# A five-layer gated graph network on eight cores: two loads change places with a third, and VectorE's first operations are put in another order

## The chip, the cores and the metric

The kernel runs on all 8 cores of one Trainium2 chip. The 32 graphs are split, 4 to each core, and every core runs the same program on its own graphs with no exchange. The metric is device time in microseconds, that of the slowest core; lower is better. A core has five engines, each of which works through its own list of instructions in order: TensorE (PE, with its weight loads as PEld), VectorE (DVE), ScalarE (ACT), GpSimd (POOL) and SyncE (SP), which here only issues DMAs and waits for them.

## The reference

Per graph there are 256 nodes with 128 features, an adjacency of 256 x 256 zeros and ones (1.6% ones) and a node mask. Cut to what matters:

```
h = relu(layernorm(x))                      # per node, no affine part
for l in range(5):
    m   = h @ weight[l]
    agg = A^T m                             # A = (adj != 0)
    r   = sigmoid(agg W_ir + b_ir + h W_hr + b_hr)
    z   = sigmoid(agg W_iz + b_iz + h W_hz + b_hz)
    n   = tanh(agg W_in + b_in + r * (h W_hn + b_hn))
    h   = (1 - z) * n + z * h
x = x + h * mask
h = relu(layernorm(x))
x = x + D^-1/2 adj D^-1/2 (h @ W_conv) + bias   # D = row sums of adj + 1e-5
```

## The kernel before

One pair of layer and graph is a unit k (k = 4 * layer + graph), 20 in all. A tile [128, 256] holds a whole graph, either with the nodes on the partitions (two blocks of 128 nodes side by side) or, after a transpose, with the features there. Each fp32 operand of a matmul is split into a high part, rounded to fp32r, and a low part, the rest; a product is made of three matmuls (high by high, low by high, high by low). The weights of message and input are multiplied together once per layer (unite, into u_hi and u_lo), so that aggregation comes first and one product gives all gates.

The first layer has a prologue of its own. Per graph c:

- VectorE: stats1(c) and moments1(c) take mean and variance of x(c), add_eps(c) adds the epsilon to the variance, norm1(c) (graphs 0 and 1 only) writes h0 = (x - mean) * inv. Graphs 2 and 3 are normed by ScalarE instead; for them negate_mean(c) is made too.
- GpSimd: root1(c) raises the variance to the power -1/2, once add_eps(c) is there; for graphs 2 and 3 shift1_of(c) multiplies that by the negated mean.
- ScalarE: norm1(2) and norm1(3) (L380) wait for shift1_of; first_n_hi(c) makes the high part of the h0 with nodes on the partitions, t_high(c) that of the transposed one.
- VectorE: first_n_lo(c) and t_low(c) make the low parts, edges(c) (L508) turns the loaded adj(c) into the fp32r tile of zeros and ones.
- TensorE: flip(c) transposes h0, gather_hi(c) and gather_lo(c) aggregate over the edges into ps_p, r_h, z_h and hn are the products with h, r_hi, r_lo, z_p and new_p those with the aggregate p, and unite(0) (L191) multiplies the two weights that w_first holds. ScalarE's u_high(0) (L375) and VectorE's u_low(0) (L516) split what unite(0) makes; p_high(c) and p_low(c) do so for the aggregate.

Some waits behind the prologue matter here. r_h(k) waits for r_done of the unit before, z_h(k) for z_done, hn(k) for rhn_done, since these results share one bank each (ps_r, ps_z, ps_hn). gather_hi(c) waits for edges(c), r_hi(0) for u_hi(0) and u_lo(0), and flip(2) for ScalarE's norm1(2). TensorE runs 12 + 4 + 1 pairs of warm-up matmuls on a tile of ones around the first products.

The orders are written out by hand, one list per engine, and nothing reorders them. SP's loads go through one queue in this order: x(0), w_recur, x(1), x(2), adj(0), w_first, adj(1), x(3), adj(2), w_rest, adj(3), w_tail, and then the four transposed adjacencies, each split over 16 DMA engines. ScalarE's list begins

```
v_high(); first_n_hi(0); t_high(0); u_high(0); p_high(0); first_n_hi(1); t_high(1); norm1(2)
reset_gate(0); first_n_hi(2); update_gate(0); p_high(1); t_high(2); sum_adj(0, 1); norm1(3)
```

and GpSimd's `root1(0); v_low(); root1(1); root1(2); shift1_of(2); join_h(0); join_h(1); root1(3); shift1_of(3)`. Neither is touched by the change.

Of the kernel before, what the change touches and what calls it, by code (L numbers as in the profile page):

```python
# [8 lines left out]
def build(nc, x, adj, adj_t, w_first, w_recur, w_rest, w_tail, out, L):  # L9
# [17 lines left out]
    def graph(k):  # L27
        return k % B
# [5 lines left out]
    with ctx:  # L34
# [12 lines left out]
        def by_graph(name):  # L47
# [6 lines left out]
        wf = sb("wf", [P, W3 + P])  # L54
# [41 lines left out]
        in_first, in_recur, in_rest, in_tail, stored = (  # L96
            sem(n) for n in ("in_first", "in_recur", "in_rest", "in_tail", "stored"))
# [36 lines left out]
        @block.sync  # L134
        def _(sp):

            def load_x(c):
                sp.dma_start(xs[c][:], x[c]).then_inc(in_x[c], 16)

            def load_adj(c):  # L140
                sp.dma_start(adjs[c][:], adj[c]).then_inc(in_adj[c], 16)

            def load_adj_t(c):
                sp.dma_start(adjts[c][:], adj_t[c]).then_inc(in_adj_t[c], 16)

            load_x(0)
            sp.dma_start(wr[:], w_recur).then_inc(in_recur, 16)
            load_x(1)
            load_x(2)
            load_adj(0)  # L150
            sp.dma_start(wf[:], w_first).then_inc(in_first, 16)
            load_adj(1)
            load_x(3)
            load_adj(2)
            sp.dma_start(wm[:], w_rest).then_inc(in_rest, 16)
            load_adj(3)
            sp.dma_start(wt[:], w_tail).then_inc(in_tail, 16)
            load_adj_t(0)
            load_adj_t(1)
            load_adj_t(2)  # L160
            load_adj_t(3)
            for c in (0, 1, 2, 3):
                if c < 2:
                    sp.wait_ge(y_by_pool[c], 1)
                else:
                    sp.wait_ge(y_by_dve[c], 1)
                sp.dma_start(out[c], y[c][:]).then_inc(stored, 16)
            sp.wait_ge(stored, 16 * B)

        @block.tensor  # L170
        def _(pe):
# [21 lines left out]
            def flip(k):  # L193

                c = graph(k)
                if layer(k) == 0:
                    pe.wait_ge(ident_done, 1)
                    if c in BY_SCALAR:
                        pe.wait_ge(h0_by_act[c], 1)
                    else:  # L200
                        pe.wait_ge(norm1_by_dve[c], H0)
                else:
                    pe.wait_ge(h_done, k - B + 1)
                if k - 1 in unite_after:
                    pe.wait_ge(u_lo_done, unite_after.index(k - 1) + 1)
                elif k:
                    pe.wait_ge(t_lo, k)
                src = h[c] if layer(k) else h0[c]
                for t in range(K):
                    last = nc.tensor.transpose(tile(ps_t, t), tile(src, t), ident[:])  # L210
                last.then_inc(t_ready, 1)

            def gather_hi(k):
                c = graph(k)
                if layer(k) == 0:
                    pe.wait_ge(nhi_first, c + 1)
                    pe.wait_ge(edge_done[c], 1)
                else:
                    pe.wait_ge(t_hi, k + 1)
                if k >= 2:  # L220
                    pe.wait_ge(p_lo_done, k - 1)
                for i in range(K):
                    nc.tensor.matmul(ps_p[k % 2][:, 0:N], tile(n_hi[c], i), edge[c][:, i * N:(i + 1) * N],  # L223
                                     start=(i == 0), stop=False)

            def gather_lo(k):
                c = graph(k)
                if layer(k) == 0:
                    pe.wait_ge(nlo_first, c + 1)
                else:  # L230
                    pe.wait_ge(t_lo, k + 1)
                for i in range(K):
                    last = nc.tensor.matmul(ps_p[k % 2][:, 0:N], tile(n_lo[c], i), edge[c][:, i * N:(i + 1) * N],  # L233
                                            start=False, stop=(i == K - 1))
                last.then_inc(p_ready, 1)
# [33 lines left out]
            def hn(k):  # L269
                h_split(k)  # L270
                if k:
                    pe.wait_ge(rhn_done, k)
                gate_h(ps_hn, 2, k, True).then_inc(hn_ready, 1)

            def r_h(k):
                h_split(k)
                if k:
                    pe.wait_ge(r_done, k)
                gate_h(ps_r, 0, k, False)

            def r_hi(k):
                gate_p_hi(ps_r, 0, k, False)

            def r_lo(k):
                gate_p_lo(ps_r, 0, k).then_inc(r_ready, 1)
# [7 lines left out]
            def z_p(k):  # L293
                gate_p_hi(ps_z, 1, k, False)
                gate_p_lo(ps_z, 1, k).then_inc(z_ready, 1)

            def new_p(k):
                if k >= 2:
                    pe.wait_ge(h_done, k - 1)
                gate_p_hi(ps_in[k % 2], 2, k, True)  # L300
                gate_p_lo(ps_in[k % 2], 2, k).then_inc(in_ready, 1)
# [35 lines left out]

            pe.wait_ge(warm_ready, 1)
            warm_up(12); flip(0); warm_up(4); z_h(0); r_h(0); warm_up(1); unite(0); gather_hi(0); gather_lo(0)
            flip(1); hn(0); gather_hi(1); r_hi(0); r_lo(0); z_p(0); new_p(0); flip(2); gather_lo(1); r_h(1)  # L340
            z_h(1); r_hi(1); gather_hi(2); hn(1); r_lo(1); z_p(1); new_p(1); flip(3); gather_lo(2); r_h(2)
            gather_hi(3); hn(2); r_hi(2); unite(1); z_h(2); r_lo(2); gather_lo(3); z_p(2); new_p(2); r_h(3)
            flip(4); r_hi(3); hn(3); r_lo(3); z_h(3); gather_hi(4); z_p(3); flip(5); gather_lo(4); r_h(4)
# [134 lines left out]
        def _(dve):  # L478

            def stats1(c):  # L480
                dve.wait_ge(in_x[c], 16)
                for t in range(K):
                    nc.vector.bn_stats(st1[c][:, t, :], tile(xs[c], t)).then_inc(norm1_by_dve[c], 1)

            def moments1(c):
                for t in range(K):
                    dve.wait_ge(norm1_by_dve[c], t + 1)
                    nc.vector.bn_aggr(mv1[c][:, 0:2, t], st1[c][:, t, :]).then_inc(norm1_by_dve[c], 1)

            def add_eps(c):  # L490
                dve.wait_ge(const_done, 3)
                dve.wait_ge(norm1_by_dve[c], MOMENTS1)
                nc.vector.tensor_tensor(ve1[c][:], mv1[c][:, 1, :], eps[:, 0:K], ALU.add).then_inc(norm1_by_dve[c], 1)

            def negate_mean(c):
                dve.wait_ge(norm1_by_dve[c], MOMENTS1)
                nc.vector.tensor_scalar(minus_mean1[c][:], mv1[c][:, 0, :], -1.0, None, ALU.mult).then_inc(norm1_by_dve[c], 1)

            def norm1(c):
                dve.wait_ge(inv1_done[c], 1)  # L500
                for t in range(K):
                    last = nc.vector.tensor_scalar(tile(h0[c], t), tile(xs[c], t), mv1[c][:, 0, t:t + 1],
                                                   inv1[c][:, t:t + 1], ALU.subtract, ALU.mult)
                last.then_inc(norm1_by_dve[c], 1)

            def edges(c):
                dve.wait_ge(in_adj[c], 16)
                nc.vector.tensor_scalar(edge[c][:], adjs[c][:], 0.0, None, ALU.not_equal).then_inc(edge_done[c], 1)  # L508
# [10 lines left out]
            def first_n_lo(c):  # L519
                dve.wait_ge(nhi_first, c + 1)  # L520
                nc.vector.scalar_tensor_tensor(n_lo[c][:], h0[c][:], 0.0, n_hi[c][:].bitcast(F32),
                                               ALU.max, ALU.subtract).then_inc(nlo_first, 1)

            def t_low(k):
                c = graph(k)
                dve.wait_ge(t_hi, k + 1)
                if layer(k) == 0:
                    nc.vector.scalar_tensor_tensor(h_lo[c][:], ps_t[:, 0:N], 0.0, h_hi[c][:].bitcast(F32),
                                                   ALU.max, ALU.subtract).then_inc(t_lo, 1)
                else:  # L530
                    nc.vector.tensor_tensor(n_lo[c][:], ps_t[:, 0:N], n_hi[c][:].bitcast(F32),  # L531
                                            ALU.subtract).then_inc(t_lo, 1)
# [83 lines left out]

            nc.vector.memset(warm[:], 1.0).then_inc(warm_ready, 1)  # L617
            stats1(0); moments1(0); add_eps(0); bias_rz(); norm1(0); stats1(1); moments1(1); add_eps(1)
            t_low(0); stats1(2); first_n_lo(0); moments1(2); edges(0); add_eps(2); negate_mean(2); norm1(1)
            edges(1); u_low(0); p_low(0); stats1(3); t_low(1); first_n_lo(1); moments1(3); add_eps(3); edges(2)  # L620
            negate_mean(3); reset_h(0); p_low(1); t_low(2); first_n_lo(2); edges(3); reset_h(1); add_in(0)
            t_low(3); first_n_lo(3); p_low(2); new_part(0); new_h(0); add_in(1); u_low(1); reset_h(2); p_low(3)
            new_part(1); t_low(4); new_h(1); reset_h(3); add_in(2); t_low(5); p_low(4); new_part(2); new_h(2)
# [130 lines left out]
```

## Time and profile before

| | |
|---|---|
| median of 3 runs | 83.63 us (83.46 to 83.78) |
| profiled execution | 83.66 us |
| span of its slowest core (4) | 81.9 us; the 8 cores 80.3 to 81.9 us |
| TensorE matmul busy | 75.8 us (93% of the span), 578 instructions |
| TensorE weight loads | 72.3 us (88%) |
| VectorE | 63.2 us (77%), 200 instructions |
| ScalarE | 58.0 us (71%), 163 instructions |
| GpSimd | 43.8 us (53%), 68 instructions |
| mean granted TensorE clock | 0.996 to 1.000 on the cores |

The page divides the span into 40 slices and prints the busy tenths of each engine. TensorE has nines in nearly all of them from the second slice on; of the first ones part is warm-up. All loads run in the first 16 us. Times of single instructions are microseconds from the start of the span of the core named.

### The profile page before, as it was taken

Reading aid. Unit: us, or ns where it says so; the run is one execution under the profiler, and the core shown is the slowest. Engines: PE = TensorE matmul, PEld = TensorE weight load, DVE = VectorE, ACT = ScalarE, POOL = GpSimd, SP = SyncE. Lnnn points to the kernel's source line nnn. Section 1 sums busy time; section 2 is a strip of 40 time slices with the busy share of each in tenths; the row PEclk is TensorE's granted clock in tenths of the full one; section 3 lists DMA queues with packets and bytes.
Section 4 is the critical chain, followed back from the end, with each engine's and each line's share of the span. In section 5 each row is a group of like instructions: output and inputs, shape, how many; then the busy total and the mean of one; then the engine's idle time right before and its main releaser. Section 6 shows DMA issues by size and latency. Waiting matters only on the chain.

```text
span 81.9 us, 1905 instructions; the slowest of 8 cores (80.3 to 81.9 us)
## 1 busy us (share of the span) xinstructions
PE 75.8 (93%) x578; PEld 72.3 (88%) x578; DVE 63.2 (77%) x200; ACT 58.0 (71%) x163; POOL 43.8 (53%) x68
## 2 busy tenths in 40 slices
PE   4999499999999999999999999999999999879960
PEld 4998379999989999989999999999999999767840
DVE  0449669999879897779878778788788999997150
ACT  6032079978799899968879896697889636468910
POOL 3047265773742937415582459364838127998330
PEclk9999999999999999999999999999999999999998
DMA  0958999300000000000000000000000000000033
GB/s 22 174 154 271 327 318 332 136 8 4 0 4 0 0 0 8 4 0 0 0 0 8 0 0 0 0 0 4 0 8 0 0 0 0 8 0 0 0 127 129
DMA packets 2889, 4.19 MB, mean 51 GB/s; under 512 B 320, under 2 KB 1600, under 8 KB 2880
## 3 DMA queue, kind: packets, MB, share of 16 engines
q1 hardware_dynamic: 2880, 4.07, 16.3%
q8 instruction: 5, 0.08, 0.4%
q14 instruction: 4, 0.03, 0.1%
HBM read 3.55 MB, written 0.52 MB: 50 GB/s over the span
## 4 chain that ended last, share of the span: by engine, by line
PE 70%; DVE 10%; DMA 8%; issue 4%; SPq 3%; ACT 2%; DVEq 0%
DMA wf<-w_first 8%; PE ps_p L223 5%; PE ps_p L233 5%; PE ps_t L210 5%; PE ps_p L323 5%; PE ps_t L191 3%; PE ps_r L252 2%; PE ps_r L262 2%; PE ps_r L253 2%; PE ps_in L267 2%; PE ps_z L262 2%; PE ps_z L267 2%; PE ps_r L263 2%; PE ps_r L251 2%; PE ps_z L263 2%
## 5 line engine op out<-in xcount | busy, mean ns | idle before, releaser
L687 POOL TENSOR_TENSOR zh<-z_g,h 128x256 f32<-128x256 f32 x20 | 14.9, 747 | 14.9 <-ACT z_g L417 14.9
L680 POOL TENSOR_TENSOR h_lo<-h,h_hi 128x256 fp32r<-128x256 f32 x16 | 11.8, 739 | 8.8 <-ACT h_hi L405 8.8
L417 ACT ACTIVATE z_g<-ps_z,b_rz 128x256 f32<-128x256 f32 x20 | 9.5, 476 | 3.1 <-PE ps_z L267 2.8
L557 DVE SCALAR_TENSOR_TENSOR ps_in<-z_g,ps_in 128x256 f32<-128x256 f32 x20 | 8.5, 424 | 3.0 <-ACT ps_in L422 2.6
L544 DVE SCALAR_TENSOR_TENSOR rhn<-ps_hn,wr,r_g 128x256 f32<-128x256 f32 x20 | 9.6, 480 | 1.5 <-ACT r_g L411 0.8
L411 ACT ACTIVATE r_g<-ps_r,b_rz 128x256 f32<-128x256 f32 x20 | 9.5, 473 | 1.6 <-PE ps_r L267 1.5
L422 ACT ACTIVATE ps_in<-ps_in,wr 128x256 f32<-128x256 f32 x20 | 9.0, 448 | 1.6 <-DVE ps_in L551 1.4
L551 DVE TENSOR_TENSOR ps_in<-ps_in,rhn 128x256 f32<-128x256 f32 x20 | 8.5, 427 | 0.9 <-PE ps_in L267 0.6
L233 PE MATMUL ps_p<-edge,n_lo 128*128 128x256 f32 x40 | 9.0, 307 | 0.0
L223 PE MATMUL ps_p<-edge,n_hi 128*128 128x256 f32 x40 | 8.7, 300 | 0.2 <-ACT n_hi L389 0.2
L563 DVE TENSOR_TENSOR h<-zh,ps_in 128x256 f32<-128x256 f32 x20 | 8.2, 411 | 0.2
L537 DVE TENSOR_TENSOR p_lo<-ps_p,p_hi 128x256 fp32r<-128x256 f32 x20 | 8.3, 415 | 0.0
L397 ACT ACTIVATE n_hi<-ps_t 128x256 fp32r<-128x256 f32 x16 | 6.2, 386 | 2.5 <-PE ps_t L210 2.1
L531 DVE TENSOR_TENSOR n_lo<-ps_t,n_hi 128x256 fp32r<-128x256 f32 x16 | 6.7, 420 | 1.5 <-ACT n_hi L397 1.5
L401 ACT ACTIVATE p_hi<-ps_p 128x256 fp32r<-128x256 f32 x20 | 7.7, 383 | 0.3 <-PE ps_p L233 0.2
L176 PE MATMUL ps_p<-warm 128*128 128x128 f32 x34 | 6.8, 377 | 1.1 <-DVE warm L617 1.1
L210 PE MATMUL ps_t<-ident,h 128*128 128x128 f32 x40 | 7.6, 272 | 0.0
L176 PEld LDWEIGHTS ps_p<-warm 128*128 128x128 f32 x34 | 6.4, 289 | 1.1 <-DVE warm L617 1.1
L223 PEld LDWEIGHTS ps_p<-edge,n_hi 128*128 128x128 f32 x40 | 6.3, 188 | 0.9 <-ACT n_hi L389 0.4
L233 PEld LDWEIGHTS ps_p<-edge,n_lo 128*128 128x128 f32 x40 | 6.2, 189 | 0.5
L405 ACT ACTIVATE h_hi<-h 128x256 fp32r<-128x256 f32 x16 | 6.6, 413 | 0.0
L251 PE MATMUL ps_z<-h_hi,v_hi 128*128 128x256 f32 x20 | 6.3, 314 | 0.1
(111 smaller groups left out, 254.2 us busy)
## 6 DMA issues: line engine op xcount, KB each, us to landing
adjs<-adj SPq DMA_DIRECT2D x4, 256.0 KB, 7.0
adjts<-adj_t SPq DMA_DIRECT2D x4, 256.0 KB, 7.9
xs<-x SPq DMA_DIRECT2D x4, 128.0 KB, 4.0
out<-y SPq DMA_DIRECT2D x4, 128.0 KB, 1.9
wf<-w_first SPq DMA_DIRECT2D x1, 256.0 KB, 6.8
wm<-w_rest SPq DMA_DIRECT2D x1, 256.0 KB, 7.2
wt<-w_tail SPq DMA_DIRECT2D x1, 196.0 KB, 8.0
wr<-w_recur SPq DMA_DIRECT2D x1, 195.0 KB, 4.0
```

What stands on the lines that cost most here:

```text
L176: nc.tensor.matmul(ps_p[0][:, 0:P], warm[:], warm[:], start=True, stop=True)
L210: last = nc.tensor.transpose(tile(ps_t, t), tile(src, t), ident[:])
L223: nc.tensor.matmul(ps_p[k % 2][:, 0:N], tile(n_hi[c], i), edge[c][:, i * N:(i + 1) * N], start=(i == 0), stop=False)
L233: last = nc.tensor.matmul(ps_p[k % 2][:, 0:N], tile(n_lo[c], i), edge[c][:, i * N:(i + 1) * N], start=False, stop=(i == K - 1))
L411: nc.scalar.activation(r_g[graph(k)][:], ps_r[:, 0:N], ACT.Sigmoid, bias=b_rz[:, 0:1]).then_inc(r_done, 1)
L417: nc.scalar.activation(z_g[graph(k)][:], ps_z[:, 0:N], ACT.Sigmoid, bias=b_rz[:, 1:2]).then_inc(z_done, 1)
L422: nc.scalar.activation(a, a, ACT.Tanh, bias=b_ih[:, 2:3]).then_inc(n_done, 1)
L544: nc.vector.scalar_tensor_tensor(rhn[c][:], ps_hn[:, 0:N], b_hh[:, 2:3], r_g[c][:], ALU.add, ALU.mult).then_inc(rhn_done, 1)
L551: nc.vector.tensor_tensor(a, a, rhn[graph(k)][:], ALU.add).then_inc(cand_done, 1)
L557: nc.vector.scalar_tensor_tensor(a, z_g[graph(k)][:], 1.0, a, ALU.subtract, ALU.mult).then_inc(zn_done, 1)
L680: nc.gpsimd.tensor_tensor(h_lo[c][:], h[c][:], h_hi[c][:].bitcast(F32), ALU.subtract).then_inc(h_lo_done, 1)
L687: nc.gpsimd.tensor_tensor(zh[c][:], z_g[c][:], h[c][:], ALU.mult).then_inc(zh_done, 1)
```

## The change

Three lists are put in another order; no operation is added, dropped or changed. On SP, w_first and adj(0) are issued ahead of x(2) and no longer behind it, and w_first is ahead of adj(0). On TensorE, gather_hi(1) goes behind r_hi(0) and r_lo(0). On VectorE, first_n_lo(0), norm1(1) and edges(0) go ahead of stats1(2) and moments1(2), u_low(0) goes between moments1(2) and add_eps(2), and negate_mean(2) and edges(1) follow, then p_low(0).

```diff
             load_x(1)
+            sp.dma_start(wf[:], w_first).then_inc(in_first, 16)
+            load_adj(0)
             load_x(2)
-            load_adj(0)
-            sp.dma_start(wf[:], w_first).then_inc(in_first, 16)
             load_adj(1)
...
-            flip(1); hn(0); gather_hi(1); r_hi(0); r_lo(0); z_p(0); new_p(0); flip(2); gather_lo(1); r_h(1)
+            flip(1); hn(0); r_hi(0); r_lo(0); gather_hi(1); z_p(0); new_p(0); flip(2); gather_lo(1); r_h(1)
...
-            t_low(0); stats1(2); first_n_lo(0); moments1(2); edges(0); add_eps(2); negate_mean(2); norm1(1)
-            edges(1); u_low(0); p_low(0); stats1(3); t_low(1); first_n_lo(1); moments1(3); add_eps(3); edges(2)
+            t_low(0); first_n_lo(0); norm1(1); edges(0); stats1(2); moments1(2); u_low(0); add_eps(2)
+            negate_mean(2); edges(1); p_low(0); stats1(3); t_low(1); first_n_lo(1); moments1(3); add_eps(3); edges(2)
```

## Rows read from the trace of the kernel before

**Rows 1.** Spans and clock of the cores (two of eight).

```profile
core 0: 81.2 us, clock 1.000
core 4: 81.9 us, clock 0.996
```

**Rows 2.** Stretch of core 4; busy us: its length, PE, PEld, DVE, ACT, POOL; clock, DMA.

```profile
20.00:62.00 42.00, 42.00 (x349) 41.20 (x348) 34.72 (x92) 35.81 (x107) 22.82 (x31) 1.00 0.01 2
```

**Rows 3.** Chain of waits, core 4: start us, us, what.

```profile
3.06 6.76 DMA wf<-w_first
...
9.86 0.93 PE ps_in L191 x2
```

**Rows 4.** Timeline, TensorE, core 4: start us, us, engine, line, operation, out<-in.

```profile
8.43 0.38 PE L176 MATMUL ps_p<-warm 128*128 128x128 f32 x2
...
14.24 0.33 PE L251 MATMUL ps_z<-h_hi,v_hi 128*128 128x256 f32 x1
```

**Rows 5.** Timeline, ScalarE, core 4.

```profile
12.14 0.87 ACT L380 ACTIVATE h<-xs,shift,inv 128x128 f32<-128x128 f32 x2
...
13.60 0.47 ACT L417 ACTIVATE z_g<-ps_z,b_rz 128x256 f32<-128x256 f32 x1
...
15.10 0.88 ACT L380 ACTIVATE h<-xs,shift,inv 128x128 f32<-128x128 f32 x2
```

**Rows 6.** DMA issues of the page: count, KB each, us to landing.

```profile
adjs<-adj SPq DMA_DIRECT2D x4, 256.0 KB, 7.0
...
xs<-x SPq DMA_DIRECT2D x4, 128.0 KB, 4.0
```

**Rows 7.** Timeline, VectorE, core 4.

```profile
5.76 0.48 DVE L483 BATCH_NORM_STATS2 st<-xs 128x6 f32<-128x128 f32 x2
6.16 0.30 DVE L488 BATCH_NORM_AGGREGATE mv<-st 128x2 f32<-128x6 f32 x2
...
9.16 0.43 DVE L508 TENSOR_SCALAR edge<-adjs 128x512 fp32r<-128x512 f32 x1 [0.79 <-DMA adjs<-adj]
9.50 0.15 DVE L493 TENSOR_TENSOR ve<-mv,eps 128x2 f32<-128x2 f32 x1
9.57 0.16 DVE L497 TENSOR_SCALAR minus_mean<-mv 128x2 f32<-128x2 f32 x1
...
10.52 0.43 DVE L508 TENSOR_SCALAR edge<-adjs 128x512 fp32r<-128x512 f32 x1 [0.28 <-DMA adjs<-adj]
11.34 0.56 DVE L516 TENSOR_TENSOR u_lo<-ps_in,u_hi 128x384 fp32r<-128x384 f32 x1 [0.39 <-ACT u_hi L375]
11.81 0.42 DVE L537 TENSOR_TENSOR p_lo<-ps_p,p_hi 128x256 fp32r<-128x256 f32 x1
...
13.19 0.24 DVE L488 BATCH_NORM_AGGREGATE mv<-st 128x2 f32<-128x6 f32 x2
13.54 0.35 DVE L493 TENSOR_TENSOR ve<-mv,eps 128x2 f32<-128x2 f32 x1
13.81 0.41 DVE L508 TENSOR_SCALAR edge<-adjs 128x512 fp32r<-128x512 f32 x1
```

**Rows 8.** Timeline of core 0, which did not wait for w_first.

```profile
8.99 0.81 PE L191 MATMUL ps_in<-wf 128*128 128x384 f32 x2
9.83 0.49 ACT L375 ACTIVATE u_hi<-ps_in 128x384 fp32r<-128x384 f32 x1 [2.45 <-PE ps_in L191]
10.36 0.56 DVE L516 TENSOR_TENSOR u_lo<-ps_in,u_hi 128x384 fp32r<-128x384 f32 x1 [0.34 <-ACT u_hi L375]
11.15 0.87 ACT L380 ACTIVATE h<-xs,shift,inv 128x128 f32<-128x128 f32 x2
```

**Rows 9.** Timeline, GpSimd, core 4.

```profile
9.74 0.80 POOL L653 TENSOR_TENSOR inv<-ve,minus_half 128x2 f32<-128x2 f32 x1 [1.92 <-DVE minus_mean L497]
...
13.97 0.82 POOL L653 TENSOR_TENSOR inv<-ve,minus_half 128x2 f32<-128x2 f32 x1
14.87 0.20 POOL L658 TENSOR_TENSOR shift<-minus_mean,inv 128x2 f32<-128x2 f32 x1
```

## The prediction

> **What bounds the kernel now.** I read the spans of the cores first, then the busy time by stretch, then the chain of waits, and last the order of instructions on VectorE, GpSimd, ScalarE and TensorE of the slowest core. The slowest core, 4, has 81.9 us [rows 1]; the profiled execution took 83.66 us, so 1.76 us lie around the span, and it stands 0.03 us above the median of 83.63. From 20 to 62 us TensorE is busy 42.00 us of 42 [rows 2]: what is lost or won in the prologue goes through to the end, since nothing later has slack to swallow it. So the question is where the prologue hands over to the full TensorE, and when.
>
> The chain goes through one long piece: the load of w_first, issued at 3.06, landed at 9.82, and unite(0) starts on it at 9.86 [rows 3]. The last warm-up pair before it ended at 8.43 + 0.38 = 8.81 [rows 4], so TensorE sat 1.05 us (9.86 - 8.81). That is the wait that the change touches. The chain follows TensorE from there, but a second chain runs at its side and meets it: ScalarE's norm1(2) starts at 12.14, and behind it, without a gap, come reset_gate(0), first_n_hi(2) and update_gate(0), whose z_g starts at 13.60, 1.46 later, and ends at 14.07 [rows 5]. z_h(1) on TensorE waits for that z_g (it reuses its bank) and starts at 14.24, 0.17 after; its first matmul takes 0.33 [rows 4]. So at 14.2 us both chains are level, and whichever the change delays sets the time.
>
> **The change part by part.**
>
> SP: w_first takes the place of x(2) in the one queue, x(2) that of w_first at 3.06 [rows 3], and adj(0) stays between them. I let landings follow the bytes ahead. x(2) now ends behind the same sum of bytes as w_first did, so it lands at about 9.82 on core 4. adj(0) has 256 KB of w_first ahead of it where it had the 128 KB of x(2) [rows 6]. 256 KB took 9.82 - 9.16 = 0.66 (edges(0) started at 9.16 on adj(0)) [rows 3, 7], so adj(0) lands 0.33 later, at 9.49. w_first lands before adj(0) did, 9.16; I take it as there by 8.8, when TensorE is free. Bounds: 0.3 us on either side. adj(1) and all later loads have the same bytes ahead and cost nothing.
>
> TensorE: unite(0) then starts at 8.65 to 8.85 (right behind the warm-up), u_hi 0.84 behind it as on core 0 (8.99 to 9.83 [rows 8]), and u_low could start 0.53 behind u_hi (9.83 to 10.36 [rows 8]), at about 10.0 to 10.2. gather_hi(0) waits for edges(0), which runs from 9.52 to 9.95. gather_hi(1) behind r_lo(0) swaps neighbours in a stretch where TensorE waits anyway; I cost it at nothing, and if that cover went it would be its two matmuls, about 0.25 (0.12 each in the stream).
>
> VectorE: t_low(0), first_n_lo(0) and norm1(1) come in the idle time before adj(0), at no cost. Behind edges(0), stats1(2) now waits for x(2) and starts at 9.86. Stats to moments took 0.40 (5.76 to 6.16), moments to the next operation 0.35 at most (13.19 to 13.54) [rows 7]: u_low(0) starts at 9.86 + 0.40 + 0.33 = 10.59, 0.75 earlier than its 11.34. Then the point: add_eps(2) and negate_mean(2), which ran at 9.50 and 9.57 [rows 7], now stand behind u_low(0). A 384-wide u_low holds the next one back 0.47 (11.34 to 11.81) [rows 7]: add_eps(2) starts at 11.06, 1.56 later than before, and ends at 11.21 (0.15 busy).
>
> GpSimd and ScalarE: root1(2) follows add_eps by 0.08 (13.54 + 0.35 to 13.97), shift1_of(2) follows root1 by 0.90 (13.97 to 14.87) and norm1 on ScalarE follows that by 0.23 (14.87 to 15.10), all read from graph 3 [rows 5, 7, 9]. So root1(2) at 11.29, shift at 12.19, norm1(2) at 12.42 instead of 12.14: 0.28 late. Behind the waiting norm1(2) on ScalarE stand reset_gate(0), first_n_hi(2), update_gate(0), p_high(1); they ran back to back, so z_g moves by the same 0.28, and z_h(1) with it. The 0.17 from the end of z_g to z_h(1) hold at most about 0.1 of slack; I take none (bounds 0 and 0.1). Core 4: 81.9 + 0.28 = 82.2.
>
> On a core where w_first was no wait the loss is larger. Core 0 ran unite(0) at 8.99, u_hi at 9.83, u_low at 10.36, norm1(2) at 11.15 [rows 8], and none of the first three can move. Its add_eps(2) now comes behind that same u_low: 10.36 + 0.47 + 0.15 + 0.08 + 0.90 + 0.23 = 12.19, so norm1(2) is 1.04 late, and 81.2 [rows 1] become 82.2 as well. Both kinds of core end level, at 82.2 to 82.25.
>
> Sum: 82.25 + 1.76 = 84.0 us, 0.35 above the profiled execution, 0.4% above the median. VectorE's own work gets easier: edges(1) behind negate_mean(2) (steps of 0.07, 9.50 to 9.57) starts at 11.21, p_low(0) 0.34 later at 11.55 instead of 11.81 [rows 7]. That gain of 0.26 is real, but TensorE gives it back at z_h(1). No instruction is added or dropped.
>
> How long root1(2) takes is the open price. edges(1) will start 0.08 ahead of it, as edges(2) at 13.81 started 0.16 ahead of root1(3) at 13.97, which took 0.82; root1(2) took 0.80 before, at 9.74 [rows 7, 9]. So this overlap costs a few hundredths here, and I keep 0.90 to the shift. Weighed beside it: the Trainium skill, "SBUF — State Buffer", section "SBUF: two separate sides", says that VectorE in some modes and GpSimd share one pair of ports, that the first one takes it for its whole instruction and the other fully blocks. By that rule, if edges is of such a mode, root1(2) would begin its work only when edges(1) ends, and the sum would be 84.35. The trace does not bear it out for this pair, since root1(3) began and ended within 0.82 although edges(2) covered its first 0.25.
>
> **The rivals.**
>
> (A) The head start wins. Mechanism: the stream from unite(0) sets TensorE's start and ScalarE's norm1(2) does not. For it speaks the chain, which names w_first for 6.76 us [rows 3] and not norm1. It decides if norm1(2) on core 4 starts at 11.88 or sooner, that is, if add_eps(2) is early enough. Then p_low(0) carries its 0.26 to TensorE: 83.66 - 0.26 = 83.4; with more of the 1.05 us of idle time returned, down to 82.9. Against it: add_eps(2) stands behind u_low(0) in VectorE's order, and core 0 has no w_first wait to give back.
>
> (B) Nothing moves: the two level chains each shift by a tenth, or z_h(1) has the slack of 0.1 and the later x(2) lands sooner than w_first did. 83.66, within 0.15. For it: the loads' landings differ between cores by more than the effects here; against: core 0's loss has no landing in it.
>
> (C) root1(2) is blocked by edges(1) as a whole: edges(1) runs from 11.21 to 11.64, 0.43 as at 10.52 [rows 7], and root1(2) begins 0.35 late. 84.0 + 0.35 = 84.35. For it: root1(2) and root1(3) show 0.80 and 0.82, and shift1_of waits for their end [rows 9]; against: that very overlap is in root1(3).
>
> **How the numbers follow.** Forecast 0.52 (83.85 to 84.2), A 0.18, B 0.14, C 0.16. About 0.5%, or 0.42 us, is what a measurement tells from no change: the borders are 83.21 and 84.05. The forecast lies across the upper one, half of it (0.26) on each side. Slower: 0.26 + 0.16 = 0.42. Same: 0.26 + 0.14 + 0.07 of A = 0.47. Faster: the rest of A, 0.11. The range from 83.3 to 84.4 leaves out A's lower part and the upper half of C. The likeliest case alone has 83.85 to 84.2.
>
> **What would show it.** In the changed kernel's profile: unite(0) without an idle row for w_first, at 8.6 to 9.0 on every core; u_low(0) of the late cores at about 10.6; add_eps(2) right behind u_low(0); norm1(2) later than before, by 0.3 on a core that had waited for w_first and by 1.0 on one that had not; ScalarE idle before norm1(2) with GpSimd's shift as releaser; TensorE stalled before flip(2) or z_h(1). The cores' spans should draw together near 82. I am wrong if norm1(2) starts earlier than before on the slowest core, if TensorE shows no stall between 12 and 15 us, or if x(2) lands clearly before the old landing of w_first. If root1(2) takes 1.1 us or more, C holds.

## The result, and the profile after

The changed kernel is slower by 0.4%: 83.83 us median of 20 runs (83.69 to 84.01) against 83.48 for the kernel before, also of 20 (the median of 83.63 shown above was of the first three). The ratio is 1.0039 with a 95% interval of 1.0025 to 1.0053. In a second comparison it was 1.0061 (1.0038 to 1.0084). Here and below a ratio leaves out the slow executions, those over 1.5% longer than the fastest of the same kernel or with the cores of one die longer at a lower clock, so that some ratios rest on few runs. The profiled execution took 83.75 us.

The spans of the cores, two of eight; all eight lie between 81.3 and 82.0 us, where they lay between 80.3 and 81.9:

```profile
core 0: 81.7 us, clock 1.000
...
core 4: 82.0 us, clock 1.000
```

Against [rows 1], core 4 stays about where it was, and core 0, which had not waited for w_first, has lost 0.5 us. The change lengthened the shorter spans and left the longest about where they were. In both profiled executions every core's span ends 67.6 to 68.0 us after its z_h(1) starts, so the start of z_h(1) is what has to be explained.

VectorE of core 4 (start us, us, engine, line, operation, out<-in, then idle time and who ended it):

```profile
8.61 0.42 DVE L508 TENSOR_SCALAR edge<-adjs 128x512 fp32r<-128x512 f32 x1
9.22 0.49 DVE L483 BATCH_NORM_STATS2 st<-xs 128x6 f32<-128x128 f32 x2 [0.19 <-DMA xs<-x]
9.62 0.30 DVE L488 BATCH_NORM_AGGREGATE mv<-st 128x2 f32<-128x6 f32 x2
10.38 0.56 DVE L516 TENSOR_TENSOR u_lo<-ps_in,u_hi 128x384 fp32r<-128x384 f32 x1 [0.46 <-ACT u_hi L375]
10.85 0.15 DVE L493 TENSOR_TENSOR ve<-mv,eps 128x2 f32<-128x2 f32 x1
...
11.32 0.42 DVE L537 TENSOR_TENSOR p_lo<-ps_p,p_hi 128x256 fp32r<-128x256 f32 x1
```

The moments of graph 2 were there at 9.92. add_eps(2), which needs nothing else, starts at 10.85, because u_low(0) stands ahead of it and waits until 10.38 for u_hi(0). Compare 9.50 in [rows 7].

GpSimd and ScalarE of the same core (the first row is graph 1's root1):

```profile
7.00 0.70 POOL L653 TENSOR_TENSOR inv<-ve,minus_half 128x2 f32<-128x2 f32 x1 [0.17 <-DVE ve L493]
...
11.08 0.88 POOL L653 TENSOR_TENSOR inv<-ve,minus_half 128x2 f32<-128x2 f32 x1 [3.38 <-DVE minus_mean L497]
12.04 0.19 POOL L658 TENSOR_TENSOR shift<-minus_mean,inv 128x2 f32<-128x2 f32 x1
```

```profile
12.27 0.88 ACT L380 ACTIVATE h<-xs,shift,inv 128x128 f32<-128x128 f32 x2 [0.98 <-POOL shift L658]
...
13.72 0.46 ACT L417 ACTIVATE z_g<-ps_z,b_rz 128x256 f32<-128x256 f32 x1
```

ScalarE sits 0.98 us for shift1_of(2), a wait that did not exist before [rows 5]; on the eight cores this wait is 0.53 to 0.98. And z_g follows 1.45 behind norm1(2), as it did (1.46). TensorE of the same core:

```profile
9.01 0.81 PE L191 MATMUL ps_in<-wf 128*128 128x384 f32 x2
...
12.85 0.28 PE L267 MATMUL ps_in<-p_lo,u_hi 128*128 128x256 f32 x1
13.25 0.41 PE L210 MATMUL ps_t<-ident,h 128*128 128x128 f32 x2
...
13.97 0.28 PE L253 MATMUL ps_r<-h_lo,v_hi 128*128 128x256 f32 x1
14.32 0.36 PE L251 MATMUL ps_z<-h_hi,v_hi 128*128 128x256 f32 x1
```

unite(0) begins without a wait at 9.01, 0.85 earlier than in [rows 3]; yet z_h(1) begins at 14.32, 0.08 later than in [rows 4]. Matmuls of this size start 0.12 apart where nothing holds them. flip(2) starts 0.40 after the one ahead of it (0.28 lost, until norm1(2) ended at 13.15) and z_h(1) 0.35 after (0.23 lost, until z_g ended at 14.18). From 20 to 62 us TensorE is busy 42.00 us as before, so all that follows is only shifted.

The chain of waits does not name norm1(2) or z_g here; it shows these two stalls as "issue":

```profile
13.12 0.12 issue
13.25 0.41 PE ps_t L210 x2
...
14.24 0.07 issue
14.32 0.36 PE ps_z L251
```

Core 0, with later loads, shows the other bound. Its unite(0) is early, but adj(0) and x(2) come late, at about 9.2 and 9.5:

```profile
8.40 0.81 PE L191 MATMUL ps_in<-wf 128*128 128x384 f32 x2
9.25 0.43 DVE L508 TENSOR_SCALAR edge<-adjs 128x512 fp32r<-128x512 f32 x1 [0.92 <-DMA adjs<-adj]
9.60 0.48 DVE L483 BATCH_NORM_STATS2 st<-xs 128x6 f32<-128x128 f32 x2
10.21 0.52 DVE L516 TENSOR_TENSOR u_lo<-ps_in,u_hi 128x384 fp32r<-128x384 f32 x1
12.07 0.88 ACT L380 ACTIVATE h<-xs,shift,inv 128x128 f32<-128x128 f32 x2 [0.53 <-POOL shift L658]
```

Here stats1(2) follows edges(0), u_low(0) runs right behind the moments, and norm1(2) starts 2.47 after stats1(2); cores 2, 3 and 5 are like it (2.48). On cores 1, 4 and 7 it starts 3.26 after unite(0) instead. Whichever is later holds.

### The profile page after: what moved, and what is told of

It reads as the page before. It is cut to its first block, busy times and chain, and to the rows that moved or that the text cites. A ratio compares the mean times of both kernels' runs of the same rounds, so it can differ in the third digit from the quotient of the medians.

```text
span 82.0 us, 1905 instructions; the slowest of 8 cores (81.3 to 82.0 us)
## 1 busy us (share of the span) xinstructions
PE 76.5 (93%) x578; PEld 72.7 (89%) x578; DVE 63.5 (77%) x200; ACT 57.9 (71%) x163; POOL 43.6 (53%) x68
## 4 chain that ended last, share of the span: by engine, by line
PE 80%; DVE 11%; issue 4%; ACT 1%; DVEq 0%
PE ps_p L176 8%; PE ps_t L210 6%; PE ps_p L223 5%; PE ps_p L233 5%; PE ps_p L323 5%; PE ps_t L191 3%; PE ps_z L251 3%; PE ps_r L267 3%; PE ps_r L252 3%; PE ps_r L253 3%; PE ps_r L251 3%; PE ps_z L252 2%; PE ps_z L262 2%; PE ps_z L253 2%; PE ps_in L267 2%
## 5 line engine op out<-in xcount | busy, mean ns | idle before, releaser
L653 POOL TENSOR_TENSOR inv<-ve,minus_half 128x2 f32<-128x2 f32 x4 | 3.1, 778 | 6.4 <-DVE minus_mean L497 3.4
```

## The experiments

The theory: add_eps(2), queued behind u_low(0), holds norm1(2) on ScalarE, and norm1(2) holds flip(2) and z_h(1) on TensorE. Rival 1: root1(2) on GpSimd, now beside edges(1), is what got slower. Rival 2: the later landing of x(2) holds norm1(2). All ratios are to the kernel before, timed beside it on the same chip.

**1. add_eps(2) and negate_mean(2) ahead of u_low(0), the rest as changed.**

```diff
-norm1(1); edges(0); stats1(2); moments1(2); u_low(0); add_eps(2); negate_mean(2); edges(1); p_low(0)
+norm1(1); edges(0); stats1(2); moments1(2); add_eps(2); negate_mean(2); u_low(0); edges(1); p_low(0)
```

> The changed kernel with one edit: add_eps(2) and negate_mean(2) ahead of u_low(0) instead of behind it. Theory (add_eps(2) behind u_low(0) holds norm1(2) on ScalarE, and that holds z_h(1)): on core 4, or a core like it, add_eps(2) at moments1(2) + 0.35, norm1(2) starts as soon as ScalarE is through with t_high(1), about 11.3 to 11.6 instead of 12.27, without a wait of 0.98 for shift1_of; z_h(1) at 13.6 to 13.8 instead of 14.32, so 0.5 to 0.7 us below the changed kernel: 83.1 to 83.3, ratio to the kernel before 0.995 to 0.998. Rival 1 (root1(2) beside edges(1) is what holds it): root1(2) no longer meets edges(1), so it falls from 0.88 to 0.70, and the gain is those 0.18 us alone: 83.65. Rival 2 (the later landing of x(2) holds it): stats1(2) starts where it did, norm1(2) earlier by no more than 0.2, ratio 1.002 or more.

Measured: 0.9964 (0.9927 to 1.0000), from six runs. The same kernel was timed a second time:

> The first experiment's kernel once more (add_eps(2) and negate_mean(2) ahead of u_low(0)), for a narrower interval beside the next two. Theory: 0.5 us below the kernel before, ratio 0.993 to 0.997. Rival 2 (x(2)'s landing holds norm1(2) whatever the order): ratio 1.000 or more.

Measured: 83.30 us median, 0.9980 (0.9958 to 1.0001), from twelve runs. In the first profiled execution (83.19 us) core 4 has, on VectorE, GpSimd, ScalarE and TensorE:

```profile
9.77 0.16 DVE L493 TENSOR_TENSOR ve<-mv,eps 128x2 f32<-128x2 f32 x1
...
10.33 0.56 DVE L516 TENSOR_TENSOR u_lo<-ps_in,u_hi 128x384 fp32r<-128x384 f32 x1 [0.32 <-ACT u_hi L375]
```

```profile
10.02 0.70 POOL L653 TENSOR_TENSOR inv<-ve,minus_half 128x2 f32<-128x2 f32 x1 [2.38 <-DVE minus_mean L497]
...
11.13 0.87 ACT L380 ACTIVATE h<-xs,shift,inv 128x128 f32<-128x128 f32 x2
...
13.62 0.28 PE L251 MATMUL ps_z<-h_hi,v_hi 128*128 128x256 f32 x1
```

add_eps(2) is 1.08 earlier at the price of nothing (u_low(0) waits for u_hi(0) all the same), norm1(2) starts 1.14 earlier with no wait, and z_h(1) starts 13.62 instead of 14.32. Cores 0 and 6 have no wait either. On the other five norm1(2) still waits for shift1_of(2), 0.24 to 0.57 us; core 1, whose x(2) came at 9.28:

```profile
11.49 0.88 ACT L380 ACTIVATE h<-xs,shift,inv 128x128 f32<-128x128 f32 x2 [0.57 <-POOL shift L658]
```

There norm1(2) starts 2.18 to 2.31 behind stats1(2), where it was 2.47 on such cores. So the place in VectorE's list costs most where u_low(0) waits for u_hi(0), and 0.2 to 0.3 where the loads are late; what is left on the late cores is rival 2's. Rival 1 allowed a gain of 0.18 and rival 2 a ratio of 1.002 or more, so neither is the main cause. The first expected ratio (0.995 to 0.998) was met; the second expectation, 0.5 us below the kernel before, came out as 0.15 to 0.3, at the edge of what the intervals tell.

**2. The new order of loads alone**, VectorE and TensorE as before, timed twice:

> The kernel before with the new order of loads alone; VectorE and TensorE as before. Theory: stats1(2), second in VectorE's list, now waits for x(2) at about 9.2 to 9.8, and first_n_lo(0), edges(0), norm1(1) and the rest stand behind it: edges(0) ends near 11, gather_hi(0) starts about 0.7 later than before, norm1(2) about 12.4: 0.4 to 0.8 us slower than before, ratio 1.005 to 1.010. Rival (the loads are what gains, VectorE's order hides it): w_first is no wait any more, TensorE starts its stream earlier, ratio 0.997 or less.

> The second experiment's kernel once more (the kernel before with the new order of loads alone), since its interval reached from 0.998 to 1.006 and did not part the theories. Theory: stats1(2) waits for x(2) with edges(0), norm1(1), u_low(0) and p_low(0) behind it: 0.4 to 0.8 us slower, ratio 1.004 to 1.010. Rival (the loads gain whatever VectorE's order): 0.997 or less.

Measured: 1.0019 (0.9978 to 1.0060), from five runs, and 1.0122 (1.0048 to 1.0196), from two. The first parts nothing. The second says slower but not by how much: its two runs are 83.85 and 85.01 us, and in the longer one core 5 alone has 83.2 us where the others have 81.8 to 82.3. VectorE of core 2 in the run of 83.85 us shows why the old order suffers:

```profile
9.30 0.49 DVE L483 BATCH_NORM_STATS2 st<-xs 128x6 f32<-128x128 f32 x2 [1.52 <-DMA xs<-x]
...
11.48 0.55 DVE L516 TENSOR_TENSOR u_lo<-ps_in,u_hi 128x384 fp32r<-128x384 f32 x1
```

stats1(2), which stands right behind t_low(0) in the old list, now waits 1.52 us for x(2), and u_low(0) runs at 11.48 although its unite(0) started at 8.93. The new loads need a new VectorE order; the question was only which.

**3. The new VectorE order alone**, loads and TensorE as before.

> The kernel before with the new VectorE order alone; loads and TensorE as before. Theory: add_eps(2) stands behind u_low(0), and u_low(0) waits for the late w_first, so norm1(2) starts 3.2 to 3.3 after unite(0) on every core instead of 2.2 to 2.3: 0.9 to 1.0 us slower, 84.4 to 84.5, ratio 1.010 to 1.012. Rival 2 (x(2)'s late landing holds norm1(2) in the changed kernel): x(2) is early here, so nothing is lost: ratio 1.000. Rival 1 (root1(2) beside edges(1)): a loss of 0.1 to 0.2, ratio 1.002.

Measured: 1.0193 (1.0127 to 1.0260), from four runs; the profiled one took 84.45 us. TensorE, VectorE, ScalarE and TensorE again, core 5:

```profile
9.33 0.91 PE L191 MATMUL ps_in<-wf 128*128 128x384 f32 x2 [0.18 <-DMA wf<-w_first]
...
10.81 0.56 DVE L516 TENSOR_TENSOR u_lo<-ps_in,u_hi 128x384 fp32r<-128x384 f32 x1 [1.12 <-ACT u_hi L375]
11.28 0.15 DVE L493 TENSOR_TENSOR ve<-mv,eps 128x2 f32<-128x2 f32 x1
...
12.70 0.88 ACT L380 ACTIVATE h<-xs,shift,inv 128x128 f32<-128x128 f32 x2 [0.97 <-POOL shift L658]
...
14.75 0.36 PE L251 MATMUL ps_z<-h_hi,v_hi 128*128 128x256 f32 x1
```

x(2) is early here and norm1(2) still starts 3.37 after unite(0), where it started 2.28 after it on core 4 (9.86 to 12.14 [rows 3, 5]): 1.09 late. On the eight cores it is 3.26 to 3.37. Rival 2 expected no loss and so falls as the main cause, rival 1 expected 0.1 to 0.2. The ratio is above the 1.012 that 1.0 us makes. The profiled execution lies 0.80 above 83.65, the median of the 22 runs of the kernel before that the ratio uses; the other three (84.87 to 85.41) were longer, and why stays open.

**4. The new TensorE order alone.**

> The kernel before with gather_hi(1) behind r_hi(0) and r_lo(0) alone. Theory: TensorE waits at that place anyway, r_lo(0) goes out when p_low(0) ends at 12.23 on a core like 4, gather_hi(1) right behind it, z_p(0) within 0.05 of before: ratio 1.000, within 0.001. Rival (the swap costs its two matmuls): 0.25 us slower, ratio 1.003.

Measured: 1.0020 (0.9979 to 1.0061), which tells nothing at this size. TensorE of core 4 does:

```profile
9.11 0.91 PE L191 MATMUL ps_in<-wf 128*128 128x384 f32 x2 [0.76 <-DMA wf<-w_first]
...
13.51 0.28 PE L251 MATMUL ps_z<-h_hi,v_hi 128*128 128x256 f32 x1
```

4.40 from unite(0) to z_h(1) where it was 4.38 [rows 3, 4]. The swap costs about 0.02, not its two matmuls.

**5. As 1, with p_low(0) also ahead of edges(1).**

```diff
-add_eps(2); negate_mean(2); u_low(0); edges(1); p_low(0)
+add_eps(2); negate_mean(2); u_low(0); p_low(0); edges(1)
```

> The first experiment's kernel with p_low(0) also ahead of edges(1). There z_h(1) started 0.4 after z_g had ended on the slowest cores, so TensorE's own stream holds, and that stream waits for p_low(0) at r_lo(0). Theory: p_low(0) starts 0.35 to 0.4 earlier, at u_low(0) + 0.47; gather_hi(1) then waits for edges(1) and starts 0.2 to 0.26 earlier; z_h(1) 0.2 earlier on cores where norm1(2) does not wait, 0.1 at most where it does: 0.1 to 0.2 us below the first experiment's kernel, ratio to the kernel before 0.991 to 0.996. Rival (norm1(2) on ScalarE still holds every core): no gain, the same ratio as the first experiment's kernel.

Measured: 1.0011 (0.9985 to 1.0037): a miss. First a row of its profile from VectorE of core 4 (the slowest, 82.0 us), then two of core 1, VectorE and GpSimd:

```profile
9.80 0.49 DVE L483 BATCH_NORM_STATS2 st<-xs 128x6 f32<-128x128 f32 x2 [0.72 <-DMA xs<-x]
```

```profile
10.52 0.94 DVE L508 TENSOR_SCALAR edge<-adjs 128x512 fp32r<-128x512 f32 x1
...
10.44 0.73 POOL L674 TENSOR_TENSOR h<-h_hi,h_lo 128x256 f32<-128x256 f32 x1
```

On core 4 x(2) was late and norm1(2) followed at 12.06, 2.26 behind stats1(2): with add_eps(2) out of the way, x(2) is the next bound. On core 1, where x(2) was early, join_h(0) on GpSimd started 0.08 ahead of edges(1), and edges(1) took 0.94 for 0.42, which gave back what p_low(0) had won. On cores 2, 3, 6 and 7, where norm1(2) does not wait, z_h(1) starts 4.58 after unite(0), against 4.62 to 4.66 on such cores of experiment 1: the expected 0.2 was 0.04 to 0.08.

**6. As changed, with p_low(0) ahead of edges(1)**, so that root1(2) has p_low(0) beside it.

> The changed kernel with p_low(0) ahead of edges(1), so that root1(2) on GpSimd runs beside p_low(0) and no longer beside edges(1), which takes root1(2) 0.88 there. Theory (an overlap with edges costs root1(2) a tenth or so): root1(2) 0.80 to 0.83, norm1(2) 0.05 to 0.08 after unite(0) earlier than in the changed kernel (3.18 to 3.21 in place of 3.26 on cores that do not wait for x(2)), time within 0.1 us. Rival 1 (edges(1) holds the whole of root1(2)): root1(2) 0.70 or less, and norm1(2) 0.18 to 0.35 earlier.

VectorE, GpSimd and ScalarE of core 3, whose unite(0) started at 9.00:

```profile
11.32 0.42 DVE L508 TENSOR_SCALAR edge<-adjs 128x512 fp32r<-128x512 f32 x1
...
11.07 0.70 POOL L653 TENSOR_TENSOR inv<-ve,minus_half 128x2 f32<-128x2 f32 x1 [3.51 <-DVE minus_mean L497]
...
12.08 0.88 ACT L380 ACTIVATE h<-xs,shift,inv 128x128 f32<-128x128 f32 x2 [0.80 <-POOL shift L658]
```

root1(2) takes 0.70, not 0.80 to 0.83, and norm1(2) starts 3.08 after unite(0) instead of 3.26. So rival 1 has its number right: edges(1) just ahead of root1(2) costs it 0.18. It is a sixth of the 1.1 by which norm1(2) is late. root1(2) is not alone here either, since edges(1) starts 0.25 behind it, and that cost it nothing on seven cores; on core 5, where edges(1) starts 0.45 behind it, it took 0.91. The single time was 83.91 us, as the changed kernel's: on core 2 unite(0) was late itself, at 9.31.

**7. As 1, with the loads in the old order.**

> The first experiment's kernel with the loads in the order of the kernel before: x(2), adj(0), w_first. Theory: norm1(2) does not wait, but unite(0) waits for w_first again, so the stream starts where it did before: ratio 0.998 to 1.001. That would put the gain of the first experiment on the loads. Rival (VectorE's new order is what gains, the loads do nothing): ratio as the first experiment's kernel, 0.994 to 0.997.

Measured: 1.0035 (1.0012 to 1.0058), slower than either theory said. Its profiled execution took 85.05 us, with w_first late on cores 0 and 1 (unite(0) at 10.45 and 10.29), so only distances within one core are read. VectorE and GpSimd of core 6:

```profile
10.83 0.56 DVE L516 TENSOR_TENSOR u_lo<-ps_in,u_hi 128x384 fp32r<-128x384 f32 x1 [0.71 <-ACT u_hi L375]
11.30 0.75 DVE L508 TENSOR_SCALAR edge<-adjs 128x512 fp32r<-128x512 f32 x1
11.98 0.41 DVE L537 TENSOR_TENSOR p_lo<-ps_p,p_hi 128x256 fp32r<-128x256 f32 x1
...
11.04 0.73 POOL L674 TENSOR_TENSOR h<-h_hi,h_lo 128x256 f32<-128x256 f32 x1
```

p_low(0) starts 1.15 after u_low(0), where it started 0.47 after it [rows 7]: edges(1) stands between them, and join_h(0), which root1(2) now frees early, makes it longer. With the old loads the new VectorE order is a cost; the gain of experiment 1 (83.30 us beside this 83.88) hangs on the loads.

**8. As 1, with x(2) ahead of adj(0)** and graph 2's statistics ahead of edges(0).

> The first experiment's kernel with x(2) ahead of adj(0) on SP (order x(1), w_first, x(2), adj(0)) and graph 2's statistics, add_eps(2) and negate_mean(2) ahead of edges(0) on VectorE. In the two experiments before this one the slow executions were those in which x(2) landed late on some core, and norm1(2) there started 2.25 after stats1(2). Theory: x(2) lands 0.6 earlier than there, norm1(2) waits on no core, adj(0) lands where x(2) did, and edges(0) is still in time for p_low(0); z_h(1) 4.6 to 4.7 after unite(0) on every core, none above 13.7: spans at most 81.5, 83.0 to 83.2, ratio 0.994 to 0.997. Rival (adj(0) is late in its turn and holds gather_hi(0) and with it p_low(0)): ratio 0.999 or more.

Measured: 1.0018 (0.9999 to 1.0038), a miss. norm1(2) waits on no core, as expected. But p_low(0) is late. On core 2, the slowest, VectorE and GpSimd show edges(1) holding it once more:

```profile
10.85 0.99 DVE L508 TENSOR_SCALAR edge<-adjs 128x512 fp32r<-128x512 f32 x1
11.76 0.41 DVE L537 TENSOR_TENSOR p_lo<-ps_p,p_hi 128x256 fp32r<-128x256 f32 x1
...
10.82 0.74 POOL L674 TENSOR_TENSOR h<-h_hi,h_lo 128x256 f32<-128x256 f32 x1
```

join_h(0) ran from 10.82 to 11.56, and edges(1) ended 0.28 after it. On cores 0, 4, 6 and 7 p_low(0) waits for p_high(0) instead; TensorE and VectorE of core 0:

```profile
10.34 0.47 PE L223 MATMUL ps_p<-edge,n_hi 128*128 128x256 f32 x2 [0.98 <-DVE edge L508]
...
11.50 0.42 DVE L537 TENSOR_TENSOR p_lo<-ps_p,p_hi 128x256 fp32r<-128x256 f32 x1 [0.51 <-ACT p_hi L401]
```

On every core gather_hi(0) waits for edges(0), 0.30 to 0.98 us, which is the rival's path. But no edges(0) waits for adj(0) here: it starts right behind negate_mean(2), so its new place in VectorE's list holds it, not the load.

**9. As 5, with z_p(0) ahead of gather_hi(1) on TensorE.**

> The kernel with add_eps(2), negate_mean(2) and p_low(0) each ahead (that of the fifth experiment), and on TensorE z_p(0) ahead of gather_hi(1), so that TensorE has work while edges(1) is made. Theory: where norm1(2) does not wait for x(2), TensorE's stream sets z_h(1), and it moves by about 0.4: z_h(1) 4.1 to 4.3 after unite(0) instead of 4.6; where x(2) is late, z_h(1) stays 4.3 after stats1(2) starts (2.25 to norm1(2) and 2.05 from there), as in the first experiment. The slowest core is then one with a late x(2): 83.0 to 83.3, ratio 0.993 to 0.998. Rival (TensorE's stream is held by something else, as p_high(0) or edges(1)): z_h(1) 4.5 or more after unite(0) on every core and no gain over the first experiment.

Measured: 1.0027 (1.0007 to 1.0047), a miss. On core 6, the slowest (82.2 us), adj(0) and x(2) were both late:

```profile
9.93 0.43 DVE L508 TENSOR_SCALAR edge<-adjs 128x512 fp32r<-128x512 f32 x1 [1.28 <-DMA adjs<-adj]
10.27 0.48 DVE L483 BATCH_NORM_STATS2 st<-xs 128x6 f32<-128x128 f32 x2
```

norm1(2) started 2.26 behind that stats1(2), at 12.53, and z_h(1) at 14.58. On core 5, with early loads, edges(1) met join_h(0) and took 0.87. Core 5 is the only one on which norm1(2) does not wait, and z_h(1) starts 4.84 after unite(0) there, where 4.1 to 4.3 was expected. How much of the miss is landings and how much order stays open, since experiment 1 was not timed beside it.

**The changed kernel again**, beside 2 and 8:

> The changed kernel itself, beside the two others on the same chip. Theory: as measured, 0.3 to 0.45 us above the kernel before, ratio 1.003 to 1.005. Rival (the loss was that of one chip's landings): ratio 1.000 or less.

Measured: 1.0061 (1.0038 to 1.0084): slower, by 0.22% more than in the first comparison, with intervals that overlap.

No version here beats both kernels beyond doubt. Experiment 1 was never timed beside the changed kernel, but lies below it by their ratios to the kernel before: 0.9964 and 0.9980 against 1.0039 and 1.0061, with no interval of the one touching one of the other. It is 0.2 to 0.4% below the kernel before in two comparisons, each with an interval that ends at 1.000.

## Why the prediction was right

**unite(0).** Right: no core waits for w_first; on all eight unite(0) starts 0.21 to 0.25 behind the start of the last warm-up pair. The time said, 8.6 to 9.0, holds on cores 4 and 7 (9.01 and 8.92); the other six start at 8.15 to 8.40. Five cores were through with their warm-up 0.3 to 0.8 earlier than in the execution before.

**The loads.** That x(2) and adj(0) would come later is seen on core 0. The landings said for core 4 (9.49 and 9.82) did not recur: there they were at 8.61 or sooner and 9.2. So x(2) landed 0.6 before the old landing of w_first, which the prediction had named as a sign of being wrong. Landings of different executions can't be subtracted. Each core thus had the bound that was forecast for the other: on core 4 it came from unite(0), not from x(2), and on core 0 from adj(0) and x(2), not from unite(0). Both bounds had been sized nearly right, 3.26 after unite(0) on cores 1, 4 and 7 (3.20 was worked out for core 0) and 2.47 after stats1(2) on core 0 (2.56 worked out); that the slowest core came out near is in part luck.

**How late norm1(2) is.** On the cores that had not waited for w_first it starts 0.82 to 1.17 later than before, where 1.0 was said. On those that had, 0.3 was said, and it is 0.13 later on core 4, 1.16 later on core 7, and 0.05 and 0.13 earlier on cores 1 and 5.

**add_eps(2) behind u_low(0).** Right to the hundredth on core 4: 0.47 behind the start of u_low(0), root1(2) 0.08 behind add_eps's end. Experiments 1 and 3 show it as the cause, by taking it away and by putting the VectorE order in without the new loads.

**root1(2) beside edges(1).** Mis-sized: 0.90 from root1 to shift was taken from graph 3, 0.96 was measured, since root1(2) took 0.88 and not 0.82. With VectorE idle root1 takes 0.70 (graph 1's, at 7.00 on core 4), so the overlap costs 0.18 and not "a few hundredths"; the 0.80 and 0.82 read before lay above that already. Rival C, 0.35 for a full block, is off by as much to the other side. The rule of the Trainium skill ("SBUF — State Buffer", section "SBUF: two separate sides"), that the later of the two fully blocks, is thus half borne out in this direction. In the other, edges(1) behind a join_h(0) that has begun, rows come nearer to it: edges(1) ended 0.28 after the join's end, where all of its 0.42 would come after it by that rule.

**Where TensorE pays.** The sum went by z_h(1), with flip(2) only among the signs; flip(2) pays first, 0.28 of the 0.51 on core 4. Both wait for the same norm1(2).

**gather_hi(1) moved.** Costed at nothing, measured at 0.02 (experiment 4).

**The sum.** 0.35 above the profiled execution was said, and the medians lie 0.35 apart. That the two figures are equal is luck: the profiled executions lie 0.09 apart (83.66 and 83.75), core 4's span grew by 0.1 where 0.28 was worked out, and core 0's by 0.5 where 1.04 was. The absolute 84.0 was 0.17 too high: 83.48 is the median of before over 20 runs, where 83.63 was known. The two effects that the sum lacked, root1(2)'s extra 0.06 and earlier landings, go opposite ways. So the mechanism held, and the sizes by core did not. Rival A falls: the head start of 0.85 on core 4 was real, but norm1(2) started at 12.27 and not by 11.88, and even without most of the wait on ScalarE (experiment 1) the time is only 0.15 to 0.3 below that of the kernel before.

## What to carry to other kernels

When an operation is moved in an in-order list, look for the small one that lands behind it: add_eps(2) takes 0.15 us, but it heads a chain through GpSimd and ScalarE, and behind an operation that waits for another engine it came 1.1 us late, of which 0.51 reached TensorE on core 4. A wait on the chain is worth removing only up to the next chain that runs level with it; read both at the point where they meet. And judge a kernel of many cores by the bound of each: a load that four cores waited for was the chain of the slowest, while after the edit ScalarE waited on all eight.

## What the runs showed of the hardware

VectorE's edges (128x512, 0.42 us alone) took 0.75 to 0.99 us where GpSimd's join_h(0) had started 0.03 to 0.26 ahead of it, and ended 0.28 to 0.29 after the join's end (the cores shown of experiments 5, 7 and 8; core 5 of 9). Where these orders freed join_h(0) just before edges(1), VectorE thus paid 0.3 to 0.6 us. In the other direction, GpSimd's root1 took 0.70 with VectorE idle, 0.88 when edges(1) had started 0.09 ahead of it, and 0.70 again when edges(1) started 0.25 behind it (experiment 6).
